# Four graph layers on eight cores: the same 621 steps of a fixed table in another order

## The chip, the cores and the metric

The kernel runs on one Trainium2 chip, on all 8 of its cores. Each core has its own engines: PE (TensorE, matrix products), DVE (VectorE), ACT (ScalarE), POOL (GpSimd) and SP (SyncE, which here only starts transfers). The time is that of the slowest core in microseconds of the device. The cores do not exchange data: each computes four of the 32 graphs.

## The reference

Input are x (32 graphs, 256 nodes, 256 features, float32) and adj (32, 256, 256, int32, zeros and ones with ones on the diagonal). Four layers follow one another, each on the result of the one before:

```
L0  n = ln1(x); q,k,v = n@w + b, 8 heads of 32
    s = q@k.T/sqrt(32) + where(adj>0, 0.1*adj*adj, -inf); a = softmax(s)
    x1 = x + (a@v)@wo + bo
    x2 = x1 + gelu(ln2(x1)@w1 + b1)@w2 + b2          (w1: 256x1024)
L1  q,k,v = x@W + b, 8 heads; masked softmax attention; ln(x + h@Wo + bo)
L2  one head of 256: sc = (x@Wq)@(x@Wk).T/16, masked; ln(x + (softmax(sc)@(x@Wv))@Wo + bo)
L3  for each of 4 labels d: weight = (adj==d)/count; agg_d = weight@h
    out = relu([agg_1..agg_4]@Wd.T + bd)
    r,z = sigmoid(out@Wi.T + h@Wh.T + b); n = tanh(out@Wni.T + bni + r*(h@Wnh.T + bnh))
    ln((1-z)*n + z*h)
```

## The kernel before, in words

A core works on four graphs: two side by side (slots 0 and 1), two after one another in each slot (turns). A graph's activations are 256 x 256, kept as two row tiles of 128 partitions (a 128x512 tile in the trace). A matrix product in float32 is made of three products of rounded parts: each factor is split into a high part (tTh, qh, kh, hh, WH) and a low part (tTl, ql, kl, hl, WL), and L1255, L1257 and L1262 are high by high, high by low and low by high. ACT or POOL writes a high part, DVE the low part. Weights come from memory through two ring buffers (rc) and are split by POOL (L606, L609), or, for the first ones, by ACT and DVE (L747, L935).

The work of one graph is cut into steps, each named with its slot and part. What an engine does for a step is a small function in that engine's block; `walk` (L440) goes through the one table STEPS (from L78) on every engine, and the engine runs its own part of a step where it has one. So the order of the table is the order of each engine's queue, nothing is chosen while the kernel runs, and an engine that waits in a step holds back all its later ones. Waits are on counts that `Tally` derives from the table, so a step waits for what stood ahead of it there. The steps that come up below, with their lines:

- stats (DVE L1009 to L1016, then a power on POOL L615), centre (L1033), norm (L1043), turn (PE L1360, ACT copies the high part L779, DVE turn_low L1050): a layer norm and its transpose.
- first, first_low (L747, L935): ACT's and DVE's half of the first weights' split. gains (L919 to L929): nine small DVE instructions that make scaled biases.
- qk (PE; ACT adds the bias, L796), qk_low (DVE L1059, tiles ql and kl), v.
- pair (PE L1395): scores of two heads. score: DVE adds the mask bias and takes the row maximum nmax (L1071), ACT makes the exponential and the row sum (L809). turn_p (PE L1408, ACT copies to PT, L779): transposes P. pv (L1425). recip, recip_turn (L1078, L1081, L1437): one over the row sums. heads (L1090), heads_low (L1096). proj (PE, DVE adds L1109).
- up (PE; ACT gelu L829; POOL high part hh L672), up_low (DVE hl L1113), down, mlp_sum (L1133): the MLP, whose hidden tile comes in four quarters.
- split (POOL): one 256 x 256 weight piece out of the ring; when it is done, SP may load the next but one piece (L524). prep_*, keeps (DVE L991, L994): mask data; keeps finds the rows with no neighbour. residual (POOL L667): adds a bias row to the residual. fold2 (PE L1339, ACT L760): a product of two weights.

The main call on a queue, from `walk` and `split` of POOL:

```
for step in STEPS:
    tally.enter(step)
    if step[0] in ops:
        ops[step[0]](*step[1:])
...
e.tensor_scalar(hi, part, 1.0, 0.0, ALU.mult, ALU.add).then_inc(split_hi, 1)
wait(split_hi, "split")
e.tensor_tensor(lo, part, f32(hi), ALU.subtract).then_inc(split_lo, 1)
```

Of the kernel before, what the change touches and what calls it, by code (L numbers as in the profile page):

```python
# [55 lines left out]
for _n in DRAM:  # L56
# [27 lines left out]
    ("second",), ("pair", 0, 0, 0), ("prep_mask", 0), ("score", 0, 0, 0), ("v", 0, 0), ("score", 0, 0, 1),
    ("load_ring",), ("centre", 1, "in"), ("turn_p", 0, 0, 0), ("pair", 0, 0, 1), ("turn_p", 0, 0, 1),
    ("score", 0, 0, 2), ("score", 0, 0, 3), ("split", "w1", 2), ("pair", 0, 0, 2), ("turn_p", 0, 0, 2),
    ("prep_copy", 1), ("norm", 1, "in"), ("score", 0, 0, 5), ("turn", 1, "in"), ("turn_p", 0, 0, 3), ("score", 0, 0, 4),
    ("prep_bias", 1), ("residual", 0, "in"), ("pair", 0, 0, 3), ("score", 0, 0, 6), ("score", 0, 0, 7), ("pv", 0, 0, 3),
# [5 lines left out]
    ("turn_p", 1, 0, 0), ("pair", 1, 0, 2), ("turn_p", 1, 0, 1), ("split", "w2", 3), ("stats", 0, "mid"),
    ("centre", 0, "mid"), ("split", "k1", 0), ("norm", 0, "mid"), ("turn_p", 1, 0, 2), ("prep_zero", 0),
    ("turn", 0, "norm"), ("turn_p", 1, 0, 3), ("split", "q1", 0), ("turn_low", 0, "norm"), ("up", 0, 0), ("up", 0, 1),
    ("residual", 1, "in"), ("score", 1, 0, 5), ("up", 0, 2), ("up", 0, 3), ("score", 1, 0, 4), ("pv", 1, 0, 3),
    ("up_low", 0, 0), ("pair", 1, 0, 3), ("up_low", 0, 1), ("up_low", 0, 2), ("score", 1, 0, 6), ("residual", 0, "mid"),
    ("down", 0, 0), ("down", 0, 1), ("score", 1, 0, 7), ("down", 0, 2), ("up_low", 0, 3), ("turn_p", 1, 0, 4),
    ("down", 0, 3), ("turn_p", 1, 0, 5), ("mlp_sum", 0), ("turn", 0, "sum"), ("recip", 1, 0), ("turn_p", 1, 0, 6),  # L100
    ("turn_low", 0, "sum"), ("recip_turn", 1, 0), ("qk", 0, 1), ("fold_o1",), ("turn_p", 1, 0, 7), ("v", 0, 1),
    ("qk_low", 0, 1), ("split", "v1", 0), ("pv", 1, 0, 7), ("heads", 1, 0), ("heads_low", 1, 0), ("split", "o1", 0),
    ("fold2", 0), ("pair", 0, 1, 0), ("score", 0, 1, 0), ("score", 0, 1, 1), ("proj", 1, "o0"), ("pair", 0, 1, 1),
# [5 lines left out]
    ("score", 0, 1, 4), ("split", "wd", 2), ("down", 1, 3), ("turn_p", 0, 1, 5), ("pv", 0, 1, 3), ("split", "ri", 0),
    ("up_low", 1, 3), ("split", "rh", 0), ("pair", 0, 1, 3), ("split", "nh", 0), ("mlp_sum", 1), ("turn", 1, "sum"),  # L110
    ("score", 0, 1, 7), ("turn_low", 1, "sum"), ("split", "zh", 0), ("turn_p", 0, 1, 4), ("score", 0, 1, 6),
    ("qk", 1, 1), ("qk_low", 1, 1), ("turn_p", 0, 1, 6), ("v", 1, 1), ("recip", 0, 1), ("turn_p", 0, 1, 7),
    ("keeps", 1), ("recip_turn", 0, 1), ("pv", 0, 1, 7), ("heads", 0, 1), ("pair", 1, 1, 0), ("keeps", 0),
    ("heads_low", 0, 1), ("turn_adj", 0), ("score", 1, 1, 1), ("score", 1, 1, 0), ("proj", 0, "o1"), ("pair", 1, 1, 1),
    ("stats", 0, "l1"), ("turn_p", 1, 1, 0), ("score", 1, 1, 2), ("split", "zi", 0), ("centre", 0, "l1"),
    ("norm", 0, "l1"), ("turn_p", 1, 1, 1), ("turn", 0, "l1"), ("score", 1, 1, 3), ("turn_p", 1, 1, 2),
    ("pair", 1, 1, 2), ("load_adj", 0, 1), ("turn_low", 0, "l1"), ("score", 1, 1, 4), ("a2", 0), ("turn_p", 1, 1, 3),
    ("score", 1, 1, 5), ("split", "ni", 0), ("score2", 0), ("pv", 1, 1, 3), ("residual", 1, "x2"), ("pair", 1, 1, 3),
    ("turn_p2", 0), ("turn_p", 1, 1, 4), ("score", 1, 1, 6), ("masks", 0), ("score", 1, 1, 7), ("z2", 0),
    ("recip", 1, 1), ("count", 0), ("turn", 0, "z2"), ("turn_p", 1, 1, 6), ("residual", 0, "l1"), ("count_low", 0),  # L120
    ("spread", 0, 0), ("turn_low", 0, "z2"), ("proj", 0, "vo2"), ("turn_p", 1, 1, 5), ("turn_p", 1, 1, 7),
    ("spread", 0, 1), ("stats", 0, "l2"), ("pv", 1, 1, 7), ("recip_turn", 1, 1), ("centre", 0, "l2"), ("load_x", 0, 1),
    ("norm", 0, "l2"), ("turn", 0, "l2"), ("hidden", 0), ("agg", 0, 0), ("turn_low", 0, "l2"), ("agg", 0, 1),
    ("agg_low", 0, 0), ("stats", 0, "in"), ("agg", 0, 2), ("prep_copy", 0), ("wd", 0, 0), ("gates_hid", 0, "r"),
    ("centre", 0, "in"), ("agg_low", 0, 1), ("agg", 0, 3), ("agg_low", 0, 2), ("wd", 0, 1), ("agg_low", 0, 3),
    ("wd", 0, 2), ("wd", 0, 3), ("relu", 0), ("prep_bias", 0), ("gates_hid", 0, "zn"), ("prep_edge", 0),
    ("norm", 0, "in"), ("turn", 0, "in"), ("relu_low", 0), ("prep_mask", 0), ("turn_low", 0, "in"), ("gates_out", 0),
    ("gates", 0), ("qk", 0, 0), ("heads", 1, 1), ("v", 0, 0), ("cand", 0), ("qk_low", 0, 0), ("pair", 0, 0, 0),
    ("heads_low", 1, 1), ("score", 0, 0, 0), ("score", 0, 0, 1), ("proj", 1, "o1"), ("turn_adj", 1), ("stats", 1, "l1"),
    ("pair", 0, 0, 1), ("centre", 1, "l1"), ("turn_p", 0, 0, 0), ("turn_back", 0), ("turn_p", 0, 0, 1),  # L130
    ("norm", 1, "l1"), ("turn", 1, "l1"), ("score", 0, 0, 3), ("score", 0, 0, 2), ("turn_low", 1, "l1"),
    ("stats", 0, "fin"), ("a2", 1), ("pair", 0, 0, 2), ("turn_p", 0, 0, 2), ("centre", 0, "fin"), ("score", 0, 0, 4),
    ("score", 0, 0, 5), ("score2", 1), ("turn_p", 0, 0, 3), ("pair", 0, 0, 3), ("masks", 1), ("residual", 0, "in"),
    ("turn_p2", 1), ("score", 0, 0, 6), ("norm", 0, "fin"), ("pv", 0, 0, 3), ("score", 0, 0, 7), ("z2", 1),
    ("count", 1), ("turn", 1, "z2"), ("residual", 1, "l1"), ("count_low", 1), ("turn_low", 1, "z2"),
    ("turn_p", 0, 0, 6), ("recip", 0, 0), ("proj", 1, "vo2"), ("load_adj", 1, 1), ("turn_p", 0, 0, 4),
    ("stats", 1, "l2"), ("turn_p", 0, 0, 5), ("spread", 1, 1), ("recip_turn", 0, 0), ("centre", 1, "l2"),
    ("turn_p", 0, 0, 7), ("spread", 1, 0), ("norm", 1, "l2"), ("hidden", 1), ("turn", 1, "l2"), ("load_x", 1, 1),
# [1536 lines left out]
```

## Time and profile before

| what | value |
|---|---|
| three runs | 373.83 us median (371.63 to 374.37) |
| profiled run | 373.84 us |
| its span, core 0 (the slowest) | 372.1 us |
| spans of the other cores | 367.6 to 370.7 us |
| PE busy | 330.2 us (89%), 2766 matmuls |
| DVE busy | 245.6 us (66%) |
| ACT busy | 206.4 us (55%) |
| POOL busy | 153.6 us (41%) |
| granted TensorE clock, cores 0 to 7 | 0.961 0.970 0.961 0.975 0.975 0.963 0.977 0.975 |

The profile is one execution. A busy share is an average over all stages. A mean clock below 1 says that TensorE had its lower level for part of the span; the view of stretches says where. A wait is put down to the instruction that released it last.

### The profile page before, as it was taken

How to read it: one execution, taken by the hardware profiler on the slowest of the kernel's cores; microseconds unless marked ns; L12 is line 12 of the kernel's file. 1: busy time of each engine (PE TensorE's matmuls, PEld its weight loads, DVE VectorE, ACT ScalarE, POOL GpSimd, SP SyncE). 2: the span in 40 equal slices, each digit the busy share in tenths (PEclk: the TensorE clock that was granted, in tenths of full speed). 3: DMA queues.
4: the chain of work that ended last, by engine and by line, in shares of the span. 5: the costliest groups of instructions: out<-in, count | busy, mean ns of one | idle time of the engine just before them, and what ended most of it. 6: DMA issues, size and time to landing. Idle time of an engine off the chain costs nothing. (4 is left out here: it accounts for less than half of the span.)

```text
span 372.1 us, 7497 instructions; the slowest of 8 cores (367.6 to 372.1 us)
## 1 busy us (share of the span) xinstructions
PE 330.2 (89%) x2766; PEld 293.8 (79%) x2766; DVE 245.6 (66%) x705; ACT 206.4 (55%) x532; POOL 153.6 (41%) x184
## 2 busy tenths in 40 slices
...
DMA packets 7764, 13.34 MB, mean 36 GB/s; under 512 B 816, under 2 KB 3888, under 8 KB 7600
## 3 DMA queue, kind: packets, MB, share of 16 engines
...
## 5 line engine op out<-in xcount | busy, mean ns | idle before, releaser
L809 ACT ACTIVATE S<-S,nmax 128x256 f32<-128x256 f32 x128 | 63.6, 499 | 12.8 <-DVE nmax L1071 12.7
L615 POOL TENSOR_TENSOR rstd<-rstd,power 128x2 f32<-128x2 f32 x20 | 16.0, 798 | 104.3 <-DVE rstd L1016 104.1
L1071 DVE CUSTOM_DVE_ANT_0 S<-bank,nb 128x256 f32<-128x256 f32 x128 | 47.4, 418 | 13.8 <-PE bank L1395 13.6
L779 ACT ACTIVATE PT<-bank 128x512 f32<-128x512 f32 x66 | 39.1, 592 | 26.8 <-PE bank L1408 18.1
L1408 PE MATMUL bank<-ident,S 128*128 128x128 f32 x256 | 43.3, 294 | 9.8 <-ACT PT L779 9.5
L1255 PE MATMUL bank<-tTh,WH 128*128 128x256 f32 x176 | 46.4, 295 | 2.5 <-ACT tTh L779 2.4
L1113 DVE TENSOR_TENSOR hl<-hf,hh 128x512 fp32r<-128x512 f32 x31 | 25.0, 810 | 32.2 <-POOL hh L672 32.2
L1257 PE MATMUL bank<-tTh,WL 128*128 128x256 f32 x176 | 45.0, 287 | 0.0
L1408 PEld LDWEIGHTS bank<-ident,S 128*128 128x128 f32 x256 | 30.2, 148 | 17.1 <-ACT PT L779 14.1
L672 POOL TENSOR_SCALAR hh<-hf 128x512 fp32r<-128x512 f32 x31 | 20.7, 668 | 55.0 <-PE bank L1262 20.7
L1255 PEld LDWEIGHTS bank<-tTh,WH 128*128 128x128 f32 x176 | 34.1, 194 | 4.4 <-ACT tTh L779 3.8
L1257 PEld LDWEIGHTS bank<-tTh,WL 128*128 128x128 f32 x176 | 34.2, 194 | 0.0
L1262 PE MATMUL bank<-tTl,WH 128*128 128x256 f32 x176 | 28.9, 288 | 0.0
L1395 PE MATMUL bank<-kh,qh 32*128 32x256 f32 x128 | 21.9, 339 | 3.6 <-DVE kl L1059 2.3
L1262 PEld LDWEIGHTS bank<-tTl,WH 128*128 128x128 f32 x176 | 24.8, 195 | 0.0
L809 ACT ACTIVATION_READ_ACCUMULATOR S<-S,nmax 128x1 f32 x128 | 24.2, 189 | 0.0
L609 POOL TENSOR_TENSOR WL<-rc,WH 128x512 fp32r<-128x512 f32 x18 | 23.5, 1306 | 1.5
L779 ACT ACTIVATE tTh<-bank 128x512 fp32r<-128x512 f32 x21 | 12.5, 597 | 17.9 <-PE bank L1360 17.8
L1360 PE MATMUL bank<-ident,nx 128*128 128x128 f32 x64 | 13.1, 316 | 10.3 <-DVE nx L1043 10.3
L1395 PEld LDWEIGHTS bank<-kh,qh 32*128 32x128 f32 x128 | 12.5, 191 | 12.1 <-issue 6.1
L1255 PE MATMUL bank<-WH,tTh 128*128 128x256 f32 x72 | 20.4, 313 | 1.1 <-ACT tTh L779 1.1
L1255 PE MATMUL bank<-hh,WH 128*128 128x256 f32 x84 | 21.3, 287 | 0.0
...
## 6 DMA issues: line engine op xcount, KB each, us to landing
rc<-weights SPq DMA_DIRECT2D x22, 256.0 KB, 2.7
...
xin<-x SPq DMA_DIRECT2D x4, 256.0 KB, 2.9
adjb<-adj SPq DMA_DIRECT2D x4, 256.0 KB, 3.8
out<-res_y SPq DMA_DIRECT2D x4, 256.0 KB, 2.1
S<-weights SPq DMA_DIRECT2D x3, 256.0 KB, 6.3
...
```

Source lines behind the costliest of these rows:

```text
L609: e.tensor_tensor(lo, part, f32(hi), ALU.subtract).then_inc(split_lo, 1)
L615: e.tensor_tensor(rstd[:, s, :], rstd[:, s, :], power[:, :], ALU.pow).then_inc(rstd_ok, 1)
L672: e.tensor_scalar(half_hi(t)[:, slot, :], half_f(t)[:, slot, :], 1.0, 0.0, ALU.mult, ALU.add).then_inc(done, 1)
L779: e.activation(dst, src, ACT.Copy).then_inc(done, 1)
L809: e.activation(S[:, h % SLOTS, r, :], S[:, h % SLOTS, r, :], ACT.Exp, bias=nmax[:, h % SLOTS, r:r + 1], scale=-1.0, accum_out=rsum[:, r, h ...
L1071: e.tensor_tensor_reduce(S[:, h % SLOTS, r, :], halved(h % 2)[:, r, :], nbias[s][a][:, r, :], 1.0, 3.3e38, ALU.add, ALU.min, nmax[:, h % S ...
L1113: tt(half_lo(t)[:, slot, :], half_f(t)[:, slot, :], f32(half_hi(t)[:, slot, :]), ALU.subtract).then_inc(done, 1)
L1255: e.matmul(dst, lh, rh, start=first and n == 0, stop=False, skip_group_check=True)
L1257: e.matmul(dst, *other, start=False, stop=False, skip_group_check=True)
L1262: ins = e.matmul(dst, *low, start=False, stop=last and n == len(terms) - 1, skip_group_check=True)
L1395: ins = e.matmul(halved(one % 2)[:, r, :], left[p:p + HD, s, c, r * P:r * P + P], right[p:p + HD, s, c, :], start=n == 0, stop=n == 2)
L1408: ins = e.transpose(halved(2)[:, k, r * P:r * P + P], S[:, h % SLOTS, r, k * P:k * P + P], ident[:, :])
```

## The change

Only the table STEPS differs: the same 621 steps, each as often as before, stand in another order, on one line more (so each later line number is higher by one). The first lines, and those around the MLP of slot 1 and the heads of the second layer:

```
 STEPS = [
-    ("load_x", 0, 0), ("load_ln",), ("stats", 0, "in"), ("first", "q0"), ("centre", 0, "in"), ("norm", 0, "in"),
...
-    ("up", 1, 3), ("down", 1, 0), ("score", 0, 1, 5), ("down", 1, 1), ("residual", 1, "mid"), ("turn_p", 0, 1, 3),
...
+    ("load_x", 0, 0), ("load_ln",), ("stats", 0, "in"), ("load_adj", 0, 0), ("load_cols",), ("prep_copy", 0),
...
+    ("turn_p", 0, 1, 1), ("turn_low", 1, "norm"), ("up", 1, 0), ("split", "wd", 3), ("up", 1, 1), ("keeps", 1),
+    ("up", 1, 2), ("keeps", 0), ("residual", 1, "mid"), ("turn_p", 0, 1, 2), ("down", 1, 0), ("up", 1, 3),
...
```

DVE at the start of the program, from the norm of the first graph to its first kl; before:

```order
L1043 SCALAR_TENSOR_TENSOR nx<-nx,rstd,rowv 128x256 x2
L935 SCALAR_TENSOR_TENSOR WL<-S,WH 128x512 x2
L919 TENSOR_TENSOR halves<-colv 128x2
...
L929 TENSOR_SCALAR PT<-ones,colv 128x128 x2
L1050 TENSOR_TENSOR tTl<-bank,tTh 128x512
L980 TENSOR_SCALAR nb<-adjb 128x512
L935 SCALAR_TENSOR_TENSOR WL<-S,WH 128x512
L1009 BN_STATS st<-xin 128x6 x2
...
L1016 TENSOR_SCALAR rstd<-mv 128x2
L1059 SCALAR_TENSOR_TENSOR ql<-bank,bias,qh 128x256 x2
L1059 SCALAR_TENSOR_TENSOR kl<-bank,colv,kh 128x256 x2
```

and in the changed kernel:

```order
L1044 SCALAR_TENSOR_TENSOR nx<-nx,rstd,rowv 128x256 x2
L981 TENSOR_SCALAR nb<-adjb 128x512
L936 SCALAR_TENSOR_TENSOR WL<-S,WH 128x512 x2
L1010 BN_STATS st<-xin 128x6 x2
...
L1017 TENSOR_SCALAR rstd<-mv 128x2
L1051 TENSOR_TENSOR tTl<-bank,tTh 128x512
L936 SCALAR_TENSOR_TENSOR WL<-S,WH 128x512
L920 TENSOR_TENSOR halves<-colv 128x2
...
L930 TENSOR_SCALAR PT<-ones,colv 128x128 x2
L1060 SCALAR_TENSOR_TENSOR ql<-bank,bias,qh 128x256 x2
L1060 SCALAR_TENSOR_TENSOR kl<-bank,colv,kh 128x256 x2
```

The gains (halves to PT) move from behind the first weights' low parts to behind the low part of v0; the statistics of slot 1 move ahead of them, and the mask's L980 moves to the front.

ACT, the first scores of the first pair of heads (S), V, and the copies of transposed P (PT); before:

```order
L809 ACTIVATE S,rsum<-S,nmax 128x256 x2
L779 ACTIVATE V<-bank 128x512
L809 ACTIVATE S,rsum<-S,nmax 128x256 x2
L779 ACTIVATE PT<-bank 128x512 x2
L809 ACTIVATE S,rsum<-S,nmax 128x256 x4
```

and in the changed kernel:

```order
L810 ACTIVATE S,rsum<-S,nmax 128x256 x4
L780 ACTIVATE V<-bank 128x512
L780 ACTIVATE PT<-bank 128x512
L810 ACTIVATE S,rsum<-S,nmax 128x256 x2
L780 ACTIVATE PT<-bank 128x512
L810 ACTIVATE S,rsum<-S,nmax 128x256 x2
```

The second score's two exponentials move ahead of V, and the third's between the two copies of P.

POOL in the MLP of slot 1, first turn (rstd is that of the norm ahead of it, WH and WL with rc are a ring weight's split, hh the high part of the hidden tile's quarters); before:

```order
L615 TENSOR_TENSOR rstd<-rstd,power 128x2
L606 TENSOR_SCALAR WH<-rc 128x512
L609 TENSOR_TENSOR WL<-rc,WH 128x512
L672 TENSOR_SCALAR hh<-hf 128x512 x4
L667 TENSOR_TENSOR res_y<-res_y,rowv 128x256 x2
L606 TENSOR_SCALAR WH<-rc 128x512
L609 TENSOR_TENSOR WL<-rc,WH 128x512
```

and in the changed kernel:

```order
L616 TENSOR_TENSOR rstd<-rstd,power 128x2
L607 TENSOR_SCALAR WH<-rc 128x512
L610 TENSOR_TENSOR WL<-rc,WH 128x512
L673 TENSOR_SCALAR hh<-hf 128x512
L607 TENSOR_SCALAR WH<-rc 128x512
L610 TENSOR_TENSOR WL<-rc,WH 128x512
L673 TENSOR_SCALAR hh<-hf 128x512 x2
L668 TENSOR_TENSOR res_y<-res_y,rowv 128x256 x2
L673 TENSOR_SCALAR hh<-hf 128x512
L607 TENSOR_SCALAR WH<-rc 128x512
L610 TENSOR_TENSOR WL<-rc,WH 128x512
```

A second split (wd 3) now stands between the first and the second hh, and the residual between the third and the fourth.

DVE around the heads of slot 0 in the second layer; before:

```order
L1078 RECIPROCAL rec<-rsum 128x16
L1081 COPY nx<-rec 128x512
L991 TENSOR_REDUCE keep<-nb 128x2
L994 TENSOR_SCALAR keep<-keep 128x2
L1090 TENSOR_TENSOR nx<-bank,nx 128x512
L991 TENSOR_REDUCE keep<-nb 128x2
L994 TENSOR_SCALAR keep<-keep 128x2
L1096 TENSOR_TENSOR tTl<-nx,tTh 128x512
L1071 ISA S,nmax<-bank,nb 128x256
```

and in the changed kernel:

```order
L1079 RECIPROCAL rec<-rsum 128x16
L1082 COPY nx<-rec 128x512
L1060 SCALAR_TENSOR_TENSOR ql<-bank,bias,qh 128x256 x2
L1060 SCALAR_TENSOR_TENSOR kl<-bank,colv,kh 128x256 x2
L1091 TENSOR_TENSOR nx<-bank,nx 128x512
L1097 TENSOR_TENSOR tTl<-nx,tTh 128x512
L1072 ISA S,nmax<-bank,nb 128x256
```

The two keeps are gone from here: they stand ahead of the hidden tile's first low part.

## Rows read from the trace of the kernel before

**Rows 1.** The page, busy time of each engine on core 0 (share of the span, instructions).

```profile
PE 330.2 (89%) x2766; PEld 293.8 (79%) x2766; DVE 245.6 (66%) x705; ACT 206.4 (55%) x532; POOL 153.6 (41%) x184
```

**Rows 2.** PE's waits on core 0: line waiting, releaser, us in total, times, longest.

```profile
PE bank L1408 <- ACT PT L779: 9.5, 16, 1.0
...
PE bank L1255 <- ACT tTh L779: 3.4, 9, 0.7
...
PE bank L1255 <- DVE res_y L1033: 0.9, 1, 0.9
...
PE bank L1437 <- DVE nx L1081: 0.6, 1, 0.6
```

**Rows 3.** Spans and mean granted TensorE clock of cores 0 and 3.

```profile
core 0: 372.1 us, clock 0.961
...
core 3: 367.7 us, clock 0.975
```

**Rows 4.** Stretches, core 0: busy us of each engine, then clock, DMA share, GB/s.

```profile
25.00:30.00 5.00, 5.00 (x44) 3.95 (x44) 3.12 (x11) 5.00 (x18) 4.70 (x5) 0.66 0.00 0
110.00:115.00 5.00, 3.08 (x26) 2.15 (x25) 4.87 (x21) 4.02 (x14) 3.71 (x4) 0.91 0.35 102
115.00:120.00 5.00, 4.79 (x26) 4.13 (x27) 2.71 (x11) 2.91 (x10) 4.07 (x5) 0.50 0.19 63
```

**Rows 5.** Stretches, core 3.

```profile
25.00:30.00 5.00, 4.01 (x44) 3.13 (x45) 2.63 (x12) 5.00 (x18) 4.12 (x6) 1.00 0.00 1
110.00:115.00 5.00, 2.78 (x11) 1.98 (x12) 4.56 (x14) 2.58 (x7) 3.91 (x5) 0.57 0.29 98
115.00:120.00 5.00, 5.00 (x29) 4.45 (x28) 1.47 (x5) 2.86 (x11) 3.50 (x5) 0.50 0.02 3
120.00:125.00 5.00, 5.00 (x50) 3.88 (x49) 2.76 (x12) 3.36 (x10) 0.00 (x0) 0.90 0.00 0
```

**Rows 6.** Timeline of ACT, core 0, opening: start, duration, instruction, idle before and releaser.

```profile
14.02 0.84 ACT L796 ACTIVATE qh<-bank,bias 128x256 fp32r<-128x256 f32 x2
...
21.52 0.60 ACT L779 ACTIVATE V<-bank 128x512 f32<-128x512 f32 x1 [0.75 <-PE bank L1262]
...
24.32 0.60 ACT L779 ACTIVATE PT<-bank 128x512 f32<-128x512 f32 x1 [0.75 <-PE bank L1408]
```

**Rows 7.** Timeline of DVE, core 0, opening.

```profile
10.75 0.15 DVE L919 TENSOR_TENSOR halves<-colv 128x2 f32<-128x2 f32 x1
...
11.37 0.47 DVE L929 TENSOR_SCALAR PT<-ones,colv 128x128 f32<-128x128 f32 x2
...
14.13 0.69 DVE L935 SCALAR_TENSOR_TENSOR WL<-S,WH 128x512 fp32r<-128x512 f32 x1 [1.36 <-ACT WH L747]
```

**Rows 8.** Timeline of PE, core 0, the first pair of scores.

```profile
17.64 0.38 PE L1395 MATMUL bank<-kh,qh 32*128 32x256 f32 x2 [1.44 <-DVE kl L1059]
```

**Rows 9.** Timeline of POOL, core 0, the split of wd 1.

```profile
85.37 0.62 POOL L606 TENSOR_SCALAR WH<-rc 128x512 fp32r<-128x512 f32 x1 [5.03 <-DMA rc<-weights]
86.08 1.28 POOL L609 TENSOR_TENSOR WL<-rc,WH 128x512 fp32r<-128x512 f32 x1
```

**Rows 10.** The page, DMA issues: what, count, KB each, median us to landing.

```profile
rc<-weights SPq DMA_DIRECT2D x22, 256.0 KB, 2.7
```

**Rows 11.** Timeline of DVE, core 7, the heads' low part in the second layer.

```profile
105.11 1.80 DVE L1096 TENSOR_TENSOR tTl<-nx,tTh 128x512 fp32r<-128x512 f32 x1
```

**Rows 12.** Timeline of DVE, core 0, the same place.

```profile
108.85 0.56 DVE L994 TENSOR_SCALAR keep<-keep 128x2 f32<-128x2 f32 x1
109.32 0.68 DVE L1096 TENSOR_TENSOR tTl<-nx,tTh 128x512 fp32r<-128x512 f32 x1
```

**Rows 13.** Groups of ACT, core 0: line, instruction, count, busy us, mean ns, idle before.

```profile
L809 ACT ACTIVATE S<-S,nmax 128x256 f32<-128x256 f32 x128 | 63.6, 499 | 12.8 <-DVE nmax L1071 12.7
...
L829 ACT ACT_TABLE_LOAD x6 | 7.7, 1283 | 0.8 <-DVE hl L1113 0.7
```

**Rows 14.** The page, the costliest groups: line, instruction, count, busy us, mean ns, idle.

```profile
L1071 DVE CUSTOM_DVE_ANT_0 S<-bank,nb 128x256 f32<-128x256 f32 x128 | 47.4, 418 | 13.8 <-PE bank L1395 13.6
```

More of the change, by code:

```diff
@@ L84 @@
[L84 to L88, printed above, removed]
@@ L94 @@
[L94 to L98, printed above, removed]
@@ L99 @@
[L99 to L103, printed above, removed]
@@ L109 @@
[L109 to L113, printed above, removed]
@@ L114 @@
[L114 to L138, printed above, removed]
@@ new lines @@
+    ("first", "k0"), ("first_low", "q0"), ("turn", 0, "in"), ("load_adj", 1, 0), ("first", "v0"), ("stats", 1, "in"),
+    ("turn_low", 0, "in"), ("first_low", "v0"), ("prep_mask", 0), ("load_second",), ("gains",), ("warm", 22),
+    ("qk", 0, 0), ("qk_low", 0, 0), ("load_ring",), ("second",), ("pair", 0, 0, 0), ("prep_copy", 1),
+    ("score", 0, 0, 0), ("score", 0, 0, 1), ("centre", 1, "in"), ("prep_edge", 1), ("prep_bias", 1), ("v", 0, 0),
+    ("pair", 0, 0, 1), ("turn_p", 0, 0, 0), ("score", 0, 0, 2), ("split", "w1", 0), ("turn_p", 0, 0, 1),
@@ new lines @@
+    ("turn_p", 0, 0, 7), ("qk_low", 1, 0), ("pair", 1, 0, 0), ("split", "w1", 3), ("pv", 0, 0, 7), ("score", 1, 0, 0),
+    ("heads", 0, 0), ("score", 1, 0, 1), ("heads_low", 0, 0), ("v", 1, 0), ("pair", 1, 0, 1), ("score", 1, 0, 3),
+    ("split", "w1", 1), ("score", 1, 0, 2), ("proj", 0, "o0"), ("split", "k1", 0), ("turn_p", 1, 0, 0),
+    ("turn_p", 1, 0, 2), ("residual", 0, "mid"), ("stats", 0, "mid"), ("pair", 1, 0, 2), ("centre", 0, "mid"),
+    ("norm", 0, "mid"), ("turn_p", 1, 0, 1), ("turn", 0, "norm"), ("score", 1, 0, 4), ("turn_low", 0, "norm"),
@@ new lines @@
+    ("turn_low", 0, "sum"), ("qk", 0, 1), ("fold_o1",), ("turn_p", 1, 0, 7), ("qk_low", 0, 1), ("v", 0, 1),
+    ("pv", 1, 0, 7), ("heads", 1, 0), ("heads_low", 1, 0), ("fold2", 0), ("pair", 0, 1, 0), ("residual", 1, "in"),
+    ("score", 0, 1, 0), ("score", 0, 1, 1), ("proj", 1, "o0"), ("turn_p", 0, 1, 0), ("pair", 0, 1, 1),
+    ("stats", 1, "mid"), ("score", 0, 1, 3), ("score", 0, 1, 2), ("centre", 1, "mid"), ("norm", 1, "mid"), ("fold2", 1),
+    ("split", "wd", 1), ("turn_p", 0, 1, 3), ("pair", 0, 1, 2), ("prep_zero", 1), ("turn", 1, "norm"),
@@ new lines @@
+    ("score", 0, 1, 7), ("residual", 1, "x2"), ("turn_low", 1, "sum"), ("qk", 1, 1), ("recip", 0, 1),
+    ("turn_p", 0, 1, 5), ("v", 1, 1), ("turn_p", 0, 1, 7), ("recip_turn", 0, 1), ("qk_low", 1, 1), ("pv", 0, 1, 7),
+    ("split", "ri", 0), ("heads", 0, 1), ("heads_low", 0, 1), ("pair", 1, 1, 0), ("score", 1, 1, 1), ("score", 1, 1, 0),
+    ("residual", 0, "x2"), ("turn_adj", 0), ("proj", 0, "o1"), ("split", "nh", 0), ("stats", 0, "l1"),
+    ("pair", 1, 1, 1), ("turn_p", 1, 1, 0), ("score", 1, 1, 2), ("centre", 0, "l1"), ("turn_p", 1, 1, 1),
@@ new lines @@
+    ("agg_low", 1, 2), ("agg", 1, 3), ("agg_low", 1, 3), ("wd", 1, 1), ("store", 0), ("wd", 1, 2), ("wd", 1, 3),
+    ("prep_edge", 1), ("relu", 1), ("centre", 1, "in"), ("norm", 1, "in"), ("gates_hid", 1, "zn"), ("prep_mask", 1),
+    ("turn", 1, "in"), ("relu_low", 1), ("turn_low", 1, "in"), ("gates_out", 1), ("gates", 1), ("heads", 0, 0),
+    ("residual", 0, "in"), ("qk", 1, 0), ("heads_low", 0, 0), ("v", 1, 0), ("cand", 1), ("qk_low", 1, 0),
+    ("pair", 1, 0, 0), ("score", 1, 0, 0), ("score", 1, 0, 1), ("proj", 0, "o0"), ("stats", 0, "mid"),
@@ new lines @@
+    ("pair", 1, 0, 1), ("turn_p", 1, 0, 0), ("score", 1, 0, 2), ("turn_p", 1, 0, 1), ("centre", 0, "mid"),
+    ("turn_back", 1), ("score", 1, 0, 3), ("norm", 0, "mid"), ("turn_p", 1, 0, 2), ("stats", 1, "fin"),
+    ("residual", 0, "mid"), ("turn", 0, "norm"), ("centre", 1, "fin"), ("pair", 1, 0, 2), ("turn_low", 0, "norm"),
+    ("turn_p", 1, 0, 3), ("up", 0, 0), ("up", 0, 1), ("up", 0, 2), ("up_low", 0, 0), ("down", 0, 0), ("norm", 1, "fin"),
+    ("up_low", 0, 1), ("down", 0, 1), ("score", 1, 0, 5), ("score", 1, 0, 4), ("up", 0, 3), ("pv", 1, 0, 3),
@@ new lines @@
+    ("prep_zero", 0), ("up_low", 0, 2), ("pair", 1, 0, 3), ("score", 1, 0, 6), ("turn_p", 1, 0, 4), ("down", 0, 2),
+    ("score", 1, 0, 7), ("up_low", 0, 3), ("keeps", 0), ("down", 0, 3), ("mlp_sum", 0), ("recip", 1, 0),
+    ("turn_p", 1, 0, 6), ("residual", 1, "in"), ("turn", 0, "sum"), ("turn_low", 0, "sum"), ("turn_p", 1, 0, 5),
+    ("recip_turn", 1, 0), ("qk", 0, 1), ("turn_p", 1, 0, 7), ("qk_low", 0, 1), ("v", 0, 1), ("pv", 1, 0, 7),
+    ("pair", 0, 1, 0), ("heads", 1, 0), ("store", 1), ("score", 0, 1, 1), ("heads_low", 1, 0), ("score", 0, 1, 0),
@@ new lines @@
+    ("proj", 1, "o0"), ("pair", 0, 1, 1), ("turn_adj", 0), ("turn_p", 0, 1, 0), ("residual", 1, "mid"),
+    ("stats", 1, "mid"), ("score", 0, 1, 3), ("centre", 1, "mid"), ("norm", 1, "mid"), ("turn_p", 0, 1, 1),
+    ("turn", 1, "norm"), ("score", 0, 1, 2), ("turn_low", 1, "norm"), ("turn_p", 0, 1, 3), ("up_low", 1, 0),
+    ("pair", 0, 1, 2), ("up", 1, 0), ("up", 1, 1), ("turn_p", 0, 1, 2), ("up", 1, 2), ("down", 1, 0), ("up", 1, 3),
+    ("down", 1, 1), ("score", 0, 1, 4), ("up_low", 1, 1), ("score", 0, 1, 5), ("up_low", 1, 2), ("down", 1, 2),
@@ new lines @@
+    ("recip_turn", 1, 1), ("keeps", 1), ("turn_p2", 0), ("masks", 0), ("pv", 1, 1, 7), ("heads", 1, 1),
+    ("heads_low", 1, 1), ("z2", 0), ("proj", 1, "o1"), ("stats", 1, "l1"), ("turn", 0, "z2"), ("turn_low", 0, "z2"),
+    ("centre", 1, "l1"), ("count", 0), ("norm", 1, "l1"), ("proj", 0, "vo2"), ("turn_adj", 1), ("count_low", 0),
+    ("turn", 1, "l1"), ("turn_low", 1, "l1"), ("stats", 0, "l2"), ("spread", 0, 0), ("centre", 0, "l2"),
+    ("spread", 0, 1), ("norm", 0, "l2"), ("a2", 1), ("hidden", 0), ("score2", 1), ("agg", 0, 0), ("masks", 1),
```

122 lines of the change are left out of this document (61 added, 61 removed).

## The prediction

> **What bounds the kernel now.** I read five views, in this order. The page's busy line [rows 1] comes first: PE is busy for 330.2 of 372.1 us (89%), DVE for 66%, the others for less. Both kernels issue the same 2766 matmuls, so the order can only touch what PE waits and how long its clock stays low. The list of PE's waits [rows 2] shows how finely the rest is split: 9.5 us over 16 waits for a copied P tile (0.6 each), 3.4 over 9 for a turned tile, single waits of 0.9 and 0.6. No one stall is large, so no one move can gain much. Next the cores' spans and granted clocks [rows 3]. The clock has two levels, 1.2 and 2.4 GHz, so a mean of 0.961 over 372.1 us is 2 x 0.039 x 372.1 = 29.0 us at the low one, and 2 x 0.025 x 367.7 = 18.4 us on core 3. Core 0's extra 10.6 us go with 4.4 us of span: a low-clock microsecond costs up to 0.4 us, less as far as core 0's stalls are also longer, and I take 0.3. Where the clock falls is in the table by stretches. Core 0 [rows 4] has 0.66 at 25 to 30 us, where core 3 [rows 5] has 1.00. On core 3 the fall lies at 110 to 125 us (0.57, 0.50, 0.90: 10.2 us low), and core 0 falls there too (0.91, then 0.50). Ahead of that fall PE works only 3.08 of 5 us on core 0 and 2.78 on core 3. So one fall belongs to a place in the program; others come on some cores only, under the same order. The timelines of two places carry the largest terms.
>
> **The sum, against core 0 of the profiled run (373.84 us: span 372.1 and 1.7 around it; the median of the runs is 373.83).**
>
> *The opening, -1.0.* From 20 to 32 us ACT works without a pause but for two gaps of 0.75 us, before the V copy and before the second P copy [rows 6]. The new order puts the second score ahead of V and the third between the two P copies, so ACT has work in both: up to 2 x 0.75 = 1.5 gained. Against it, the gains (nine small DVE instructions, 10.75 to 11.76 us, the row at 11.37 being the last) go from a place where DVE waited anyway to behind the low part of v0, which starts at 14.13 and takes 0.69 [rows 7]. ACT's q and k copies add the bias that the gains make, so they come about 1.2 us later (14.74 + 0.5 instead of 14.02), and kl, for which the first pair of scores waits 1.44 us [rows 8], about 0.5 later, since the stats that stood ahead of kl now run before. 0.5 - 1.5 = -1.0. Bounds: -1.5 with nothing lost, +0.8 with a larger delay and neither gap on the path.
>
> *The MLP of slot 1 (80 to 96 us), +0.3.* POOL's split of wd 3 now stands between the first and the second high part of the hidden tile. Its load is issued once wd 1 is split, at 86.08 + 1.28 = 87.4 [rows 9]. A ring load lands in 2.7 us (median of 22) [rows 10], so the split runs from 90.1 to 92.0, some 0.5 us less if the work before comes as much earlier, and the second high part follows at 91.5 to 92.0. With its low part (0.7, as the row at 109.32 has for the same operation on another tile [rows 12]) that is 92.2 to 92.7. PE does two ups, a P turn, one down, another up and a pair of scores in the meantime and gets to the second down at about 92.5. I take 0.3; bounds 0 and 1.4, the latter where loads land 1.1 us later.
> The row for a low part under a neighbour's load is core 7's: the same instruction took 1.80 us there beside a split, 0.68 on core 0 [rows 11, 12]. The Trainium skill, page "SBUF — State Buffer", section "Who interferes with whom", puts such a case down to a read interface that DVE, on its second SBUF operand, shares with GpSimd: the later one waits. By that rule alone the new split would cost up to a whole subtraction (1.28 us) at the hidden's low part as well, 1.6 instead of 0.3, which speaks against this change. Core 0's row at 109.32, which ran for 0.68 beside a split, bears it out only in part.
>
> *Two scores ahead of the gelus of slot 0, 0.* ACT changes its table twice less (1.28 us each), 2.6 us; the exponentials of two scores, 2 x 2 x 0.5 us, stand ahead of the first gelu [rows 13]. ACT comes out even, and PE has pairs and P turns as cover. Without that cover it costs 2.0, with the tables' time on the path it gains 2.6; these ends are in the next term's bounds.
>
> *The stretch 103 to 117 us, -0.4.* On core 0 one keep (reduction and comparison) stood ahead of the heads' low part: the comparison starts at 108.85, the low part only at 109.32 [rows 12]. Both keeps now run beside the MLP, which gives 0.4 back to PE's output projection. Two POOL splits go behind the statistics of this stretch. On core 0 that is worth nothing, on core 7 up to 1.80 - 0.68 = 1.1 us, but core 7 is not the slowest.
>
> *Everything else, -0.3.* Of PE's single waits the new order covers the 0.6 on the reciprocal turn, one of the turned-tile waits (0.4, nine in 3.4), and 0.2 of the 0.9 on the final layer norm, whose ACT and DVE chain stays [rows 2]. It adds a score ahead of a centring (two row maxima of 0.42 each, 0.5 visible [rows 14]), a residual's two rows ahead of a power and a count's low half ahead of a projection's sum (I count 0.2 for each, as for half a row maximum). -0.6 - 0.4 - 0.2 + 0.5 + 0.2 + 0.2 = -0.3. Bounds: -2.2 - 2.6 with every wait gone whole, +3 + 2 with no cover.
>
> *The clock, 0.* PE's order in the stretch that fell on both cores (P times V, two pairs, projection, P turns) is what it was, and its waits for the row maxima, the P copy and the norm remain. I keep the low-clock time as it is, though not always in the same places; bounds -3.1 and +3.1, 10.2 us x 0.3 either way.
>
> Sum: -1.0 + 0.3 + 0 - 0.4 - 0.3 = **-1.4, 372.4 us**. Two of these kernels' times can be told apart at about 1% (3.7 us); the sum is a third of it, so no change is the forecast. Own range of this case: 370.3 to 375.5.
>
> **Rivals.**
> *Faster: the common fall goes.* With keep and splits out of the way the stretch from 105 to 115 us closes enough that the clock stays up. For it: both kinds of disturbance go, and core 7 lost 1.1 us there at one instruction. Against: 0.4 us is less than the single wait for a P copy (0.6) that stays there. It is worth 10.2 x 0.3 = 3.1 us beside the contention, 1.1, on the cores that have it: 372.4 - 4.2 = 368.2. Chance 0.24.
>
> *Slower: POOL's queue blocks the MLP of slot 1.* While POOL waits for wd 3's load, the second high part cannot run, and ACT, which in the new order has three scores booked behind it, is late as well. It decides once the split ends over 0.8 us later than I computed. Then PE waits 1.4 us at the second down, inside a stretch where it had full clock, and if the clock falls at about 93 us and comes back only after the next fall would have ended, that is up to 18 us x 0.3 = 5.4: 372.4 + 1.1 + 3.1 to 5.4 = 376.6 to 378.9, 377.5 as one number. For it: POOL waited 5.03 us for wd 1's load already [rows 9]. Chance 0.19.
>
> *The order does not set the clock.* Core 0 fell at 25 us and core 3 did not, with one program [rows 4, 5]. If that share of the falls is dealt anew each run, what the weights were meant for doesn't happen; the slowest of eight cores shows the worst draw before and after. Its low-clock time could be 18 or 39 us rather than 29: 372.4 - 3.1 to 372.4 + 3.1, 372.4 in the middle. The Trainium skill, page "TensorE: Matmul & The Clock Gate", section "Part 1: The HAM clock gate (the "warmup" mystery)", says that the monitor's windows run freely and aren't reset by the start of a kernel; by that rule equal orders fall at different places, and the rows of cores 0 and 3 at 25 us agree, those at 115 us don't need it. Chance 0.17.
>
> **How the numbers follow.** The forecast case keeps 0.40. Faster by over 1% (under 370.1): 0.23 of the faster rival, 0.05 of the draw, 0.02 of the forecast, 0.30. Slower by over 1% (over 377.6): 0.12 of the slower rival, 0.02 of the draw, 0.04 of the forecast's open bounds, 0.18. The rest, 0.52, is no change. The range reaches from the faster rival with part of its bounds to the slower one's single number: 366.5 to 377.9; about one in ten lies outside on either side.
>
> **What would show it.** The opening is right if ACT's gaps before V and the second P copy are gone and the first pair starts no more than 0.8 us after 17.64. The wd term is wrong if PE's list has a wait of over 0.5 us for a hidden's low part (DVE hl) at 85 to 95 us. The stretch term is right if the heads' low part follows the heads' copy without a keep, wrong in my favour if the cores show 1.00 at 110 to 125 us. A mean clock that moves on most cores by more than 0.01 shows that the order does set the clock; then the forecast is off by 0.3 us for each low-clock microsecond, and above all that would make it wrong.

## The result: 1.3% slower

The changed kernel takes 378.0 us (median of six runs: one of 413.24, the others 377.11 to 378.68), the kernel before 373.41 (six runs, 371.63 to 375.71): ratio 1.0126, 95% interval 1.0094 to 1.0158. The forecast was 372.4 and no change. 378.0 lies above the 370.3 to 375.5 of the sum and just past 377.9, the upper end of the whole range.

In some runs, whatever the kernel, cores (mostly in pairs) had a mean clock of 0.78 to 0.93 and a longer span, so below I compare the cores with a mean clock above 0.94, called undisturbed, over all runs of a kernel. By that measure the spans are 368.1 us before (200 cores) and 372.8 after (52), with 20.6 and 26.3 us at the low clock. Over the cores of one kernel a low-clock microsecond goes with 0.35 us of span before and 0.41 after. So of the loss of 4.7 us about 2.3 goes with the clock (5.7 x 0.4, an estimate), which leaves 2.4 for waits.

The page after (its slowest core is core 2; span 375.3), busy times and granted clock in 40 slices, answers [rows 1]:

```profile
PE 333.5 (89%) x2766; PEld 296.2 (79%) x2766; DVE 249.2 (66%) x705; ACT 203.3 (54%) x530; POOL 152.3 (41%) x184
...
PEclk9975999999998899999999999997899999999995
```

The same matmuls, and the same share of the span. The clock is below full in slices 3 and 4 (19 to 38 us), 13 and 14 (113 to 131), 28 and 29 (253 to 272), and in the last. PE's list of waits (line, releaser, total, times, longest) answers [rows 2] and has one entry that was not there before:

```profile
PE bank L1409 <- ACT PT L780: 9.4, 14, 1.1
...
PE bank L1256 <- ACT tTh L780: 1.8, 4, 0.7
...
PE bank L1316 <- DVE PT L930: 1.3, 1, 1.3
```

The turned-tile waits went from 3.4 us (core 0 before) to 1.8 (core 2 after), so some of what the order was to give is there. L1316 is the product that folds a bias, and L930 the last of the gains. It points at the opening. The table, worked out from the timelines of PE, has the end of some steps as means over the eight cores of the profiled runs (us from the start), and in brackets the low-clock time up to there:

| step | before | after | after minus before |
|---|---|---|---|
| second (L1315, L1316) | 16.23 (0.0) | 18.78 (0.0) | +2.55 |
| last P times V of slot 0, first layer | 38.38 (2.6) | 42.20 (7.3) | +3.82 |
| output projection, slot 1 | 75.50 (2.6) | 79.49 (7.3) | +3.99 |
| last P times V of slot 0, second layer | 105.07 (2.6) | 109.40 (7.3) | +4.33 |
| its output projection | 108.64 (2.6) | 112.73 (7.3) | +4.09 |
| last P times V of slot 1, second layer | 136.07 (11.5) | 138.95 (13.2) | +2.88 |
| output projection of slot 1, second turn | 249.51 (13.7) | 252.17 (14.9) | +2.66 |
| last P times V of slot 0, second layer, second turn | 280.94 (14.1) | 285.16 (19.6) | +4.22 |
| last transpose | 363.27 (16.8) | 367.27 (21.8) | +4.00 |

Nearly all of the loss is made by 42 us. The first pair of scores starts 2.06 us later (17.29 and 19.35 on the mean of the cores), before any clock fell; the other 1.76 is lost from there on, where 4.7 us more are at the low clock. At 110 us the fall is shorter (8.9 to 5.9 us low) and 1.2 us comes back; at 257 us 1.6 goes again. PE's idle time, summed over a core and averaged over the eight, grew from 35.5 to 37.1 us, and all of that lies ahead of the first pair (8.1 and 9.8); behind it PE is idle for 27.4 us before and 27.3 after.

How the opening lost it, on core 3. DVE after (timeline: start, duration, instruction, idle before), answering [rows 7]:

```profile
13.57 0.68 DVE L936 SCALAR_TENSOR_TENSOR WL<-S,WH 128x512 fp32r<-128x512 f32 x1
14.17 1.25 DVE L920 TENSOR_TENSOR halves<-colv 128x2 f32<-128x2 f32 x1
...
15.52 0.47 DVE L924 TENSOR_SCALAR bias<-halves 128x4 f32<-128x4 f32 x1
...
16.18 0.87 DVE L930 TENSOR_SCALAR PT<-ones,colv 128x128 f32<-128x128 f32 x2
17.17 0.88 DVE L1060 SCALAR_TENSOR_TENSOR ql<-bank,bias,qh 128x256 fp32r<-128x256 f32 x2
17.97 0.87 DVE L1060 SCALAR_TENSOR_TENSOR kl<-bank,colv,kh 128x256 fp32r<-128x256 f32 x2
```

POOL at the same time:

```profile
13.14 0.71 POOL L616 TENSOR_TENSOR rstd<-rstd,power 128x2 f32<-128x2 f32 x1 [2.51 <-DVE rstd L1017]
13.82 1.58 POOL L645 TENSOR_TENSOR nb<-nb 128x512 f32<-128x512 f32 x1
...
16.86 1.32 POOL L636 TENSOR_TENSOR nb<-nb,adjb 128x512 f32<-128x512 f32 x1
```

And who waits for it, on ACT and on PE (answering [rows 6, 8]):

```profile
16.30 0.84 ACT L797 ACTIVATE qh<-bank,bias 128x256 fp32r<-128x256 f32 x2 [3.57 <-DVE ones_r L928]
```

```profile
17.19 1.10 PE L1316 MATMUL bank<-PT 128*128 128x256 f32 x4 [1.18 <-DVE PT L930]
...
18.89 0.39 PE L1396 MATMUL bank<-kh,qh 32*128 32x256 f32 x2 [0.59 <-DVE kl L1060]
```

The nine gains last from 14.17 to 17.05, 2.9 us, where [rows 7] have 1.1 (10.75 to 11.84). A 128x2 addition that took 0.15 now takes 1.25 and ends with POOL's mask work (15.42 and 15.40). It is so on every core of the four profiles that have this opening (after, and experiments 4, 6 and the second of 7): 1.24 to 1.26 us, against 0.15 or 0.16 in all the others. POOL's mask work (L645) can run there because the power of slot 1's statistics, which stands ahead of it on POOL, is released by DVE at 13.14; before, that came behind the gains. ACT's first q copy needs the biases and waits 3.57 us, the bias product waits 1.18, and the first pair starts at 18.89; over the eight cores 19.35 instead of 17.29. The other three profiles with this opening have 18.53 to 18.86, so the delay is 1.2 to 2.1 us.

### The profile page after: what moved, and what is told of

Its sections match the earlier page's. It is cut to its first block and busy times, and to the rows that moved or that the text cites. A ratio compares the mean times of both kernels' runs of the same rounds, so it can differ in the third digit from the quotient of the medians.

```text
span 375.3 us, 7494 instructions; the slowest of 8 cores (370.0 to 375.3 us)
## 1 busy us (share of the span) xinstructions
PE 333.5 (89%) x2766; PEld 296.2 (79%) x2766; DVE 249.2 (66%) x705; ACT 203.3 (54%) x530; POOL 152.3 (41%) x184
## 5 line engine op out<-in xcount | busy, mean ns | idle before, releaser
L810 ACT ACTIVATE S<-S,nmax 128x256 f32<-128x256 f32 x128 | 63.6, 499 | 13.6 <-DVE nmax L1072 13.2
L1072 DVE CUSTOM_DVE_ANT_0 S<-bank,nb 128x256 f32<-128x256 f32 x128 | 47.4, 418 | 15.4 <-PE bank L1396 15.1
L1256 PE MATMUL bank<-tTh,WH 128*128 128x256 f32 x176 | 48.1, 303 | 1.3 <-ACT tTh L780 1.2
L1258 PE MATMUL bank<-tTh,WL 128*128 128x256 f32 x176 | 46.4, 293 | 0.0
L1256 PEld LDWEIGHTS bank<-tTh,WH 128*128 128x128 f32 x176 | 35.3, 201 | 3.2 <-ACT tTh L780 2.3
L1258 PEld LDWEIGHTS bank<-tTh,WL 128*128 128x128 f32 x176 | 35.4, 201 | 0.0
L780 ACT ACTIVATE tTh<-bank 128x512 fp32r<-128x512 f32 x21 | 12.5, 594 | 20.4 <-PE bank L1361 20.3
L1051 DVE TENSOR_TENSOR tTl<-bank,tTh 128x512 fp32r<-128x512 f32 x21 | 14.4, 688 | 10.3 <-ACT tTh L780 10.1
```

Source lines behind the costliest of these rows:

```text
L780: e.activation(dst, src, ACT.Copy).then_inc(done, 1)
L810: e.activation(S[:, h % SLOTS, r, :], S[:, h % SLOTS, r, :], ACT.Exp, bias=nmax[:, h % SLOTS, r:r + 1], scale=-1.0, accum_out=rsum[:, r, h ...
L1072: e.tensor_tensor_reduce(S[:, h % SLOTS, r, :], halved(h % 2)[:, r, :], nbias[s][a][:, r, :], 1.0, 3.3e38, ALU.add, ALU.min, nmax[:, h % S ...
L1256: e.matmul(dst, lh, rh, start=first and n == 0, stop=False, skip_group_check=True)
L1258: e.matmul(dst, *other, start=False, stop=False, skip_group_check=True)
```

## The experiments

**1. The gains back.** Theory A is the place of the gains, theory B the landing of the weights (the first of them is split at 9.40 us on the mean of the cores after, 8.88 before; v0's load now stands ahead of the second adjacency's).

```
-  ("turn", 0, "in"), ("load_adj", 1, 0), ("first", "v0"), ("stats", 1, "in"), ("turn_low", 0, "in"),
-  ("first_low", "v0"), ("prep_mask", 0), ("load_second",), ("gains",),
+  ("turn", 0, "in"), ("gains",), ("turn_low", 0, "in"), ("load_adj", 1, 0), ("first", "v0"), ("stats", 1, "in"),
+  ("first_low", "v0"), ("prep_mask", 0), ("load_second",),
```

> The changed kernel with one edit: the nine gains and turn_low of slot 0 stand ahead of the statistics of slot 1 again. Theory A (the gains behind the low part of v0 cost the opening): the first pair of scores starts at 17.7 to 18.1 us on the mean of the cores instead of 19.35 (17.29 in the kernel before), ACT's 3.6 us wait ahead of the first q copy is gone, and the kernel takes 1.3 to 2.8 us less than the changed one: the lower end if the clock in the opening falls as before, the upper if that fall came from the late pair. Theory B (the weights land later, since v0's load now stands ahead of the second adjacency's): the pair stays after 18.8 and the time within 0.7 us of the changed kernel's.

Measured: the first pair starts at 17.59 us, the gains take 1.09 us, the low-clock time up to the last P times V of the first slot is 2.6 us as in the kernel before. Ratio to the kernel before 1.0031 (0.9943 to 1.0119); undisturbed cores 369.0 us, 3.8 less than the changed kernel's, with 21.4 us at the low clock instead of 26.3. Theory A, and a microsecond more than its upper end: this edit gives back four fifths of the loss. It moves two steps, the gains and slot 0's turn_low, so the share of the gains alone isn't shown by it. The loads, still in the new order, cost nothing that shows: over all the profiles the first split is at 8.64 to 9.40 us with the new order of the loads and at 8.72 to 9.22 with the old one, so the 9.40 was a late draw.

This run also sizes the two gaps of ACT that I hoped to fill. Core 3, ACT before, then with the gains back (both at full clock from 17 to 32 us):

```profile
18.60 0.51 ACT L809 ACTIVATE S<-S,nmax 128x256 f32<-128x256 f32 x1 [2.06 <-DVE nmax L1071]
22.43 0.60 ACT L779 ACTIVATE PT<-bank 128x512 f32<-128x512 f32 x1 [0.74 <-PE bank L1408]
32.11 0.84 ACT L796 ACTIVATE kh<-bank,colv 128x256 fp32r<-128x256 f32 x2 [0.52 <-PE bank L1262]
```

```profile
19.41 0.51 ACT L807 ACTIVATE S<-S,nmax 128x256 f32<-128x256 f32 x1 [2.14 <-DVE nmax L1069]
32.22 0.84 ACT L794 ACTIVATE kh<-bank,colv 128x256 fp32r<-128x256 f32 x2 [0.53 <-PE bank L1260]
```

ACT begins 0.81 later and is 0.11 later at 32 us: 0.7 gained, one gap of 0.74. On PE, the way from the first pair to the last P times V takes 20.4 us before on cores at full clock, and 19.8 to 20.0 with the gains back: 0.4 to 0.6. Before, this core had one such gap, not two. The other, ahead of V [rows 6], exists on core 0 alone of the eight, where the clock was low from 19 to 21 us (0.50) and PE late.

**2. The gains late in the kernel before.** The mirror: `("gains",)` moves behind `("stats", 1, "in")`, no other step does.

> The kernel before with one edit: the gains stand behind the low part of v0 and the statistics of slot 1, nothing else moves. Theory A: the first pair starts 1.5 to 2.2 us later than 17.29, and the kernel takes 1.3 to 3.5 us more than the one before (ratio 1.004 to 1.009); most of what the change lost is in this one move. Theory B: the pair starts less than 0.8 us later, ratio 1.000 to 1.003.

Measured: the pair starts at 18.03, only 0.74 later (18.16 on the six undisturbed cores), because here the gains still take 1.09 us: POOL's mask work begins while the last of them runs, and doesn't hold it up. Yet undisturbed cores take 370.7 us, 2.6 more than before, with 24.8 us at the low clock (ratio 1.0115, 0.9988 to 1.0242, so the kernel's time alone doesn't show it). Theory B's delay and theory A's price: with a pair 0.9 us later the six undisturbed cores have 9.1 us of low clock in the first 42 us, against 2.6. One profile's figure is rough here: those with the gains early have 1.7 to 5.1. Stretches of core 5, one of the two that were low longest (PE's busy time comes first, the clock after POOL):

```profile
15.00:20.00 5.00, 2.71 (x18) 2.06 (x17) 3.90 (x17) 2.09 (x5) 2.04 (x2) 0.86 0.93 318
20.00:25.00 5.00, 5.00 (x30) 4.47 (x28) 3.46 (x10) 2.93 (x10) 3.76 (x5) 0.50 0.16 60
25.00:30.00 5.00, 4.48 (x28) 3.63 (x27) 3.69 (x17) 2.93 (x11) 4.26 (x5) 0.50 0.01 3
```

The same core stood at 1.00 all through these stretches before.

**3. The whole opening back.** The first 71 common steps of the changed table, in the old order.

> The changed kernel with the first 71 common steps in the order of the kernel before (loads, gains, first scores of slot 0). Theory A: the first pair is back at 17.3 us and the low-clock time between 15 and 40 us falls from 7.2 to about 2.6 us on the mean of the cores; 3 to 4 us less than the changed kernel, ratio to the one before 1.001 to 1.005. Theory B (the later places set the loss, the opening is off the path): less than 1.5 us off, ratio over 1.008.

A miss. The pair is at 17.07, the last P times V at 38.45 (3.8 us low), as theory A says; but by the last P times V of slot 1, at 73.83 us instead of 71.04, 2.7 us are lost again (3.0 us more of low clock, a fall at 45 to 48 us on five cores, where neither kernel has one), and undisturbed cores take 372.3 us (ratio 1.0100, 0.9963 to 1.0236). That half of an order put into the other makes waits of its own is my reading; no run tests it.

**4. The second turn's MLP back.** The 69 steps around it in the old order.

> The changed kernel with the 69 steps around the second turn's MLP of slot 1 (240 to 300 us) in the order of the kernel before. Theory C (the order of this place makes the clock fall at 257 us): the fall, 4.7 us of low clock on the mean of eight cores in the changed kernel and 0.4 in the one before, shrinks to under 1.5, and the kernel takes 0.8 to 1.8 us less than the changed one, since 0.3 us of waits comes back. Theory D (where the clock falls is drawn anew in each run, or is set by when the stretch comes, 4 us later than before): the fall stays on five or more cores and the time within 0.7 us.

Undecided between C and D. After, two waits follow each other closely here (core 3, PE):

```profile
253.68 0.66 PE L1409 MATMUL bank<-ident,S 128*128 128x128 f32 x4 [0.74 <-ACT PT L780]
255.35 1.09 PE L1361 MATMUL bank<-ident,nx 128*128 128x128 f32 x4 [1.01 <-DVE nx L1044]
```

and the clock falls at 255.5. With the old order the waits are 0.78 and 0.69 again, and four of eight cores still fall, for 6.8 us each; undisturbed cores 372.0 us, 0.7 less than the changed kernel's 372.8, with an error of 0.7 (ratio to the kernel before 1.0187, 1.0071 to 1.0304). Over all profiles without filling at this place, kernels with the new order here fell on 28 of 44 undisturbed cores and those with the old one on 6 of 30. But four of these six are this run's: kernels in the old order throughout, the gains and the filling at 110 us aside, fell on 2 of 22; of them the mirror, where the place comes as late as in the changed kernel, on 1 of 6. So the order of this place by itself isn't shown to move the odds (4 of 8 against 28 of 44), nor is the later time; what in the rest of the order does, stays open.

**5. PE kept busy where it waits, in the kernel before.** 14 idle transposes, never read:

```
+  ("warm", 4, 3),   after ("proj", 0, "o1")
+  ("warm", 4, 3),   after ("turn_p", 1, 1, 0)
+  ("warm", 6, 3),   after ("turn_p", 1, 1, 1)
```

> The kernel before with 14 idle transposes added on PE (results never read), 4 behind the projection of slot 0's second layer, 4 and 6 behind the next two P turns, where PE waits 0.6 to 1.5 us for DVE and ACT at 108 to 115 us. Theory P (PE's waits there make the clock fall): the low-clock time between 105 and 140 us falls from 8.9 us to under 4 on the mean of the cores and the span by 1.5 to 2.5 us, ratio 0.993 to 0.997. Theory D (falls are drawn anew, whatever PE does there): it stays at 6 to 9 us and the time within 0.7 us or a little longer (14 transposes of 0.13 us, if the waits don't hide them).

Core 1, stretches, before and then filled:

```profile
110.00:115.00 5.00, 3.38 (x26) 2.67 (x27) 4.73 (x18) 3.25 (x12) 2.79 (x4) 0.87 0.54 157
115.00:120.00 5.00, 5.00 (x28) 4.45 (x27) 1.47 (x5) 3.14 (x10) 4.83 (x7) 0.50 0.01 3
```

```profile
110.00:115.00 5.00, 4.52 (x41) 3.55 (x40) 4.47 (x18) 3.54 (x12) 2.53 (x4) 1.00 0.55 156
115.00:120.00 5.00, 4.75 (x48) 4.16 (x50) 2.92 (x11) 4.39 (x15) 4.83 (x7) 1.00 0.01 5
```

Theory P, more clearly than expected: none of the four undisturbed cores falls at 110 us, where all eight did before, and none of four in a second profile. From the projection to the last P times V it takes 24.28 us instead of 27.43, 3.15 less. The 8.9 us of low clock there therefore cost about 0.35 each. A second timing of the same kernel:

> The kernel before with the 14 idle transposes at 108 to 115 us once more, timed in five rounds. By the first look (no low clock between 105 and 140 us, 3.1 us less from the projection to the last P times V) it should take 2 to 4 us less than the kernel before, ratio 0.990 to 0.995; 0.998 or more if the slowest core is one with other falls.

gave undisturbed cores of 365.8 us (365.0 in the first), 2.3 and 3.1 under the kernel before. The only run in which all eight cores were undisturbed took 373.39 us (slowest core 371.6): no ratio, and the gain is shown on the cores, not in the kernel's time.

**6. The same in the changed opening.** 8 transposes ahead of the bias product, 4 ahead of the first pair, the gains left late.

> The changed kernel with 12 idle transposes added on PE in the opening: 8 ahead of the product that folds a bias (where PE waits 1.3 us for the last of the gains), 4 ahead of the first pair. The late gains stay: the first pair starts at 19.3 us as in the changed kernel. Theory P (what the late gains cost beyond 2.1 us is the clock, and the clock falls for PE's waits at 16 to 20 us): low-clock time up to 40 us falls from 7.2 to under 4, the span by 1.2 to 2 us against the changed kernel's. Theory D: low-clock time stays over 6 us, the time within 0.5 us.

The low clock up to 42 us is 3.4 us; the three profiles with this opening unfilled have 7.3, 8.1 and 4.7. The stretch after the bias product (to the last P times V) takes 22.18 us instead of 23.42. The first pair starts at 18.53 (18.66 to 19.35 in those three). But undisturbed cores take 372.3, only 0.4 under the changed kernel with an error of 0.6: later it fell as often (eight of eight cores at 115 and six at 255, against seven and six), and over all runs 25.8 us are low instead of 26.3. The mechanism fits in its place, the gain on the whole isn't shown.

**7. The statistics behind the gains, and the wd split back** (one step moved each, in the changed kernel).

> The changed kernel with one step moved: the statistics of slot 1 behind the gains. POOL's mask work for slot 0 waits for those statistics' power in POOL's queue, so it no longer runs beside the gains. Theory A1 (half of the opening's loss is the gains' stretching beside POOL's two-input work, 2.9 us instead of 1.1): the gains take 1.0 to 1.3 us and the first pair starts at 17.4 to 18.1 us. Theory A2 (their place alone costs it): the gains take over 2 us or the pair starts after 18.7.

Theory A1. The gains, as late as in the changed kernel, take 1.09 us again: POOL adds slot 0's mask ahead of them, at 10.53, then waits for the statistics, and slot 1's mask work comes behind them. The first pair starts at 17.75 on the mean. Undisturbed cores take 370.2 us (12 cores, error 0.9). Core 2, DVE, POOL and PE:

```profile
14.07 0.15 DVE L917 TENSOR_TENSOR halves<-colv 128x2 f32<-128x2 f32 x1
...
14.67 0.47 DVE L927 TENSOR_SCALAR PT<-ones,colv 128x128 f32<-128x128 f32 x2
```

```profile
10.53 1.27 POOL L642 TENSOR_TENSOR nb<-nb 128x512 f32<-128x512 f32 x1
16.42 0.71 POOL L613 TENSOR_TENSOR rstd<-rstd,power 128x2 f32<-128x2 f32 x1 [4.63 <-DVE rstd L1014]
```

```profile
18.01 0.38 PE L1393 MATMUL bank<-kh,qh 32*128 32x256 f32 x2 [0.98 <-DVE kl L1057]
```

> The changed kernel with the split of wd 3 behind that of wd 0, as in the kernel before. The prediction's step on POOL's queue says 0.3 us: the way from the output projection of slot 1 to the last P times V of the next head half (29.91 us in the changed kernel, 29.57 in the one before) takes 0.2 to 0.5 us less. The slower rival (1.4 us of wait and a fall of the clock there) says 1.1 to 4 us less; nothing to be gained, if the pair moved ahead covers it, is 0.1 or less.

29.62 us against 29.91: 0.3, the step's own figure. Other kernels with the split in its new place have 29.69 to 30.14, so the 0.3 is good to about 0.2. Undisturbed cores take 371.4 us (14 cores, error 0.8).

**8. Both orders filled.** First 18 more transposes in the kernel before:

> As before, and 18 more idle transposes: 6 ahead of the first pair and 4 ahead of the second P turn in the opening, 4 and 4 ahead of the two waits at 252 to 256 us. Theory P: the low-clock time up to 40 us falls from 2.6 to under 1.5 and none is left at 250 to 270 us; 0.5 to 1.5 us less than with the 14 alone, ratio 0.986 to 0.992. The rival (they stand in the way where PE's wait is shorter than they take): 0 to 1.5 us more.

Undisturbed cores 366.2 us and 11.5 us low, against 365.8 and 12.9: less low clock, no less time. The rival, if anything. Then the changed order with the gains moved and the three places filled:

> The changed kernel with the gains ahead of the statistics of slot 1, and idle transposes at its three places of long waits: 6 in the opening, 14 at 108 to 115 us, 10 at 250 to 257 us. Theory P: no fall at the three places; with the clock held, the two orders differ by the waits alone, 0.3 to 1 us, so the time is within 1 us of that of the kernel before with the same filling, ratio to the kernel before 0.986 to 0.995. The rival (the new order costs more than the gains and the clock): 1.5 to 3 us over the kernel before with the filling.

365.2 us on undisturbed cores, no fall at 110 or 257 us on any, and 368.98 and 370.96 us in the two runs with all eight undisturbed. Timed again:

> The kernel of the last look (the changed order with the gains moved ahead, and idle transposes at the three places) once more, in five rounds. Undisturbed cores of the first timing had 365.2 us on the mean, those of the kernel before 368.0 over all its runs; the slowest of eight should be 369 to 371.5 against 373 to 374, ratio 0.989 to 0.995. If the first timing was a lucky draw of where the clock falls, 0.997 or more.

Ratio to the kernel before **0.9921** (0.9880 to 0.9962), four runs with all eight undisturbed from 368.3 to 371.8, undisturbed cores 365.0 us: 0.8% faster than the kernel before, and faster than the changed one. Its cores, three of the eight:

```profile
core 0: 367.4 us, clock 0.979
core 1: 362.3 us, clock 0.992
core 2: 370.1 us, clock 0.972
```

With falls filled, undisturbed cores take 365.2 and 365.0 us in the new order (30 transposes), 365.0 and 365.8 in the old one with 14 transposes, 366.2 with 32, each with an error of 0.3 to 0.5. So with the gains moved and the clock held the new order is no worse; whether it is up to a microsecond better isn't settled. Without the filling it is 0.9 us worse (369.0 against 368.1, with an error of 0.4).

## Why the prediction was wrong, step by step

- **The opening, -1.0 forecast, +3.8 measured by 42 us.** This step failed, in three terms. The gains' delay: I took 0.5 us from rows in which POOL was idle beside the gains. With POOL idle it is so (0.46 in the run with the statistics behind, 0.74 in the mirror). But the change also moves the statistics of slot 1 ahead of them, which releases POOL's mask work into the same 3 us, and the delay was 2.06 (1.2 to 1.6 in the other profiles). On core 0 the first pair came at 19.87, 2.2 us after 17.64, where I had allowed 0.8. ACT's gaps: 1.5 forecast, 0.7 there and 0.4 to 0.6 on PE, since one of the two rows came from a core at the low clock. The clock in the opening: 0 forecast, and 4.7 us more of it low; about 2 us of the 3.8 are left for it (3.8 - 2.1 + 0.5, an estimate).
- **The price set against the wd split (1.6)** fell due at another instruction. The first gain has two operands in SBUF; it started at 14.17 us, behind POOL's addition (13.82), ended with it at 15.4, and took 1.1 us more than with POOL idle. The Trainium skill, page "SBUF — State Buffer", section "Who interferes with whom", lets such a DVE instruction wait for a GpSimd instruction that reads SBUF and came first; the trace agrees. At the wd split, where I priced the rule as 1.6 in all, the runs have 0.3. Core 0's row at 109.32 agrees better than I wrote: DVE was first there, and it was POOL's subtraction beside it (from 109.47) that took longer, 1.67 us instead of 1.28.
- **The wd split, +0.3:** 0.29 by its own experiment, 0.34 from the output projection to the last P times V. The size is right, the way to it partly luck: my sum left out the 0.62 us that the second high part itself takes, and PE loses the 0.3 in small pieces over the last three downs, with no wait at the second on seven of eight cores. The slower rival built on it was wrong, and that the result landed on its number (377.5) is luck too: it came there by another way.
- **Two scores ahead of the gelus, 0:** +0.2 (from 42.54 to 71.04 us before, 46.37 to 75.04 after). **The heads at 103 to 117 us, -0.4:** -0.24 from P times V to the projection (3.57 to 3.33 us).
- **Everything else, -0.3:** from 136 to 217 us 80.65 became 80.29 us, with 0.9 us less at the low clock, which is worth as much: nothing is left to see. PE's idle time in this stretch is 4.7 us before and 5.0 after. I summed waits that the new order covers, but others took their place, and this term failed as well.
- **The clock, 0:** 5.7 us more, 2.3 us of time. It fell less at 110 us, more in the opening and at 257 us. The price, 0.3 us for each, was near: 0.35 to 0.41. The rival "the order does not set the clock" fell: undisturbed cores have 20.6 us of low clock before and 26.3 after, and where PE's waits at 110 us are filled it doesn't fall there. My own sign for it, a mean clock that moves by more than 0.01 on most cores, didn't come: it moved from 0.970 to 0.963 over the eight cores of the profiled runs, and by more than 0.01 on two. The Trainium skill, page "TensorE: Matmul & The Clock Gate", section "Part 1: The HAM clock gate (the "warmup" mystery)", says that the monitor's windows run freely. The traces show, as they would by that rule, that with one order some cores fall at a place and others don't (six of eight cores at 257 us in the changed kernel); that the windows are the reason isn't shown.
- The faster rival's mechanism, the common fall at 110 us, is worth what it said (3.15 us against 3.1), once the idle transposes take the fall away. The change only shortened it (8.9 to 5.9 us).
